# A two-layer graph attention kernel: the second layer's mask added on VectorE with the row maxima, low halves of the first layer's probabilities on GpSimd, and a new order of the steps

**Profile.** The page is one execution under the profiler, slowest core; times in us unless marked ns, Lnnn a source line. Parts: engine busy times, 40 slices in busy tenths (PEclk is TensorE's granted clock), DMA queues, the critical chain, the costliest instruction groups (busy, mean ns, idle before and its releaser), DMA issues. The chain is left out here.

```text
span 2390.2 us, 80704 instructions
## 1 busy us (share of the span) xinstructions
PE 2282.8 (96%) x30272; PEld 1849.5 (77%) x30272; DVE 2108.4 (88%) x3979; ACT 2118.1 (89%) x5963; POOL 1718.8 (72%) x1879
## 2 busy tenths in 40 slices
PE   3899999999999999999999999999999999999984
PEld 2678778788788788788887877877877878888863
DVE  4789989999999998999999998998998999999963
ACT  4699989999999999999999999999999999999973
POOL 5467767777777777777777777777776777777763
PEclk7999999999999999999999999999999999999997
DMA  6456756756756756756666765675675675685653
GB/s 166 85 92 115 134 104 120 133 112 113 142 107 113 138 108 112 138 108 116 134 117 108 133 123 107 128 129 105 124 129 108 121 142 104 114 141 107 110 94 67
DMA packets 950372, 280.83 MB, mean 117 GB/s; under 512 B 879073, under 2 KB 949473, under 8 KB 949986
## 3 DMA queue, kind: packets, MB, share of 16 engines
q1 hardware_dynamic: 948128, 275.42, 62.6%
q10 hardware_dynamic: 1858, 0.27, 0.1%
HBM read 40.12 MB, written 16.78 MB: 24 GB/s over the span
## 5 line engine op out<-in xcount | busy, mean ns | idle before, releaser
L970 DVE TENSOR_TENSOR pm<-pT,bank 128x4096 f16<-128x4096 f16 x256 | 573.5, 2280 | 8.3 <-DMA pT<-p0h 8.2
L470 PE MATMUL bank<-wv,xT 128*128 128x512 f16 (+1 forms) x2304 | 450.5, 346 | 0.0
L766 ACT ACTIVATE bank<-bank,p_nmax 128x128 f32<-128x128 f32 x1024 | 356.9, 371 | 28.8 <-DVE p_nmax L956 25.3
L470 PEld LDWEIGHTS bank<-wv,xT 128*128 128x128 f16 x2304 | 221.0, 98 | 179.0 <-issue 19.3
L1200 POOL TENSOR_TENSOR h<-h_f,h 128x512 f16<-128x512 f32 (+1 forms) x257 | 294.6, 1167 | 88.5 <-ACT h L740 88.3
L470 PE MATMUL bank<-yT,w 128*128 128x256 f16 x3072 | 356.9, 273 | 0.0
L470 PE MATMUL bank<-w,h 128*128 128x256 f16 x3072 | 345.6, 272 | 2.7 <-POOL h L1200 2.7
L1200 POOL TENSOR_TENSOR x_rows<-x,x_rows 128x512 f16<-128x512 f32 x128 | 148.2, 1158 | 270.4 <-ACT x_rows L809 157.8
L755 ACT ACTIVATE p<-p,p_nmax 128x128 f32<-128x128 f32 x1024 | 337.0, 436 | 0.8
L470 PEld LDWEIGHTS bank<-yT,w 128*128 128x128 f16 x3072 | 295.5, 98 | 41.2
L470 PEld LDWEIGHTS bank<-w,h 128*128 128x128 f16 x3072 | 295.9, 98 | 36.2 <-issue 2.8
(11 more groups left out here) (107 smaller groups left out, 4859.9 us busy)
## 6 DMA issues: line engine op xcount, KB each, us to landing
x_sb<-in_x_dram SPq DMA_DIRECT2D x64, 256.0 KB, 3.0
adj_i<-in_adj_dram SPq DMA_DIRECT2D x128, 128.0 KB, 2.8
out_dram<-x2b SPq DMA_DIRECT2D x64, 256.0 KB, 2.9
xT<-x_rows SPq DMA_TRANSPOSE x128, 3.2
pT<-p0h SPq DMA_TRANSPOSE x128, 4.6
oT<-o_rows SPq DMA_TRANSPOSE x128, 3.2
pT<-p1h SPq DMA_TRANSPOSE x128, 5.0
pm<-in_L_gnn_Wv_dram SPq DMA_DIRECT2D x4, 256.0 KB, 6.3
```

What stands on the lines that cost most here:

```text
L470: last = nc.tensor.matmul(o, l, r, start=(first and k == 0), stop=(final and k == len(todo) - 1))
L766: last = nc.scalar.activation(ps(f"s0_{r}")[:, at:at + P], ps(f"s0_{r}")[:, at:at + P], ACT.Exp, bias=p0_nmax[:, r, g, c:c + 1], accum_out ...
L970: V_.tensor_tensor(pm0[g][:, s], pT0[g][:, s].unsqueeze(1).broadcast_to([P, REL, HEADS, P]), edges[:, g].unsqueeze(2).broadcast_to([P, REL ...
```

**Old kernel.**

- median of three runs: 2392.83 us (2391.24 to 2400.36)
- the profiled execution: 2393.2 us, span 2390.2 us
- TensorE busy: 2282.8 us, 96% of the span
- ScalarE busy: 2118.1 us, 89%
- VectorE busy: 2108.4 us, 88%
- GpSimd busy: 1718.8 us, 72%
- DMA, mean of 16 engines: 117 GB/s
- TensorE's granted clock, mean: 0.984 (1.00 in most of the middle, 0.50 from 30 to 36 us)

**Task.**

```python
# layer 0
q, k = heads(src @ Wq + bq), heads(src @ Wk + bk)
attn = softmax(q @ k.T / sqrt(32))
for r in range(4):                                   # four edge types
    out += (attn * (adj_matrix == r)) @ heads(src @ Wv[r] + bv[r])
x = ln(src + out @ Wo + bo, g1, beta1)
x = ln(x + gelu(x @ W1 + b1) @ W2 + b2, g2, beta2)
# layer 1
q, k, v = heads(x @ Wq), heads(x @ Wk), heads(x @ Wv)
e = q @ k.T
e = where(e >= 0, e, 0.2 * e)
attn = softmax(where(adj > 0, e, -9e15))
h = layernorm(attn @ v, g1, b1)
out = layernorm(concat(h, x) @ Wffn.T, g2, b2) + x
```

**Change tried.**

- **Mask.** The identity matmuls are gone. `no_edge` writes NEG/ALPHA or 0 as f32 in place over the loaded adjacency `adj1_i`. `max_1` is now a `tensor_tensor_reduce`: it reads a score bank and the mask, writes their sum to `p1` in SBUF and takes the row maximum by the accumulator, four instructions of 128 columns for each bank. The semaphore `p1_max` frees the banks. Prelu works on `p1` in SBUF; a Prelu of the 16 maxima (`leaky_max_1`) and a negation on VectorE (`negated_max_1`) come ahead of the exponentials.
- **First layer's probabilities.** `exp_0` writes to two SBUF buffers `p0` in turn, and frees the bank. `probs_low_0` moves from VectorE to GpSimd. `exp_0` of row r waits for the low half of row r - 2.
- **Order.** All five lists and the bank table are new. The value biases are put down in two visits of two matmuls.
- **The first steps.** Pair 1's rows are loaded earlier, W1 and W2 are loaded from ScalarE's queue and split before the first q is read out, Wo becomes one of the later weights, and GpSimd's folding of the gain and its weight splitting come behind the first low halves.

```diff
+    ("o0_0", 1, 2, "o0_added", 2, 1),
+    ("s1_0", 5, 4, "p1_max", 4, 1),
+    ("s1_1", 0, 4, "p1_max", 4, 2),
+    ("s1_2", 2, 4, "p1_max", 4, 3),
+    ("s1_3", 3, 4, "p1_max", 4, 4),
+    ("o0_1", 6, 2, "o0_added", 2, 2),
...
+    ("v0_0", 2, 1, "v0_lo", 4, 1),
+    ("v0_1", 4, 1, "v0_lo", 4, 2),
+    ("o1_1", 3, 5, "o1_scaled", 2, 2),
...
                 def load_adj1(m):
                     if past(m):
-                        sp.wait_ge(S["adj1_mask"], m)
+                        sp.wait_ge(S["p1_max"], 4 * m)
...
-                    pe.wait_ge(S["adj1_mask"], m + 1)
-                    for r in range(ROWS):
-                        nc.tensor.matmul(ps(f"s1_{r}")[:], ident16[:], neg_mask[:].unsqueeze(2).broadcast_to([P, G, C, P]),
-                                         start=True, stop=False)
...
                 def leaky_1(m, r):
-                    act.wait_ge(S["s1_ps"], m + 1)
...
-                    nc.scalar.activation(p1[:, r].rearrange("p g c j -> p (g c j)"), ps(f"s1_{r}")[:], ACT.Prelu,
-                                         alpha=ALPHA).then_inc(S["s1_leaky"], 1)
+                    act.wait_ge(S["p1_max"], 4 * m + r + 1)
+                    rows = p1[:, r].rearrange("p g c j -> p (g c j)")
+                    nc.scalar.activation(rows, rows, ACT.Prelu, alpha=ALPHA).then_inc(S["s1_leaky"], 1)
+
+                def leaky_max_1(m):
+                    act.wait_ge(S["p1_max"], 4 * m + 4)
+                    if past(m):
+                        act.wait_ge(S["p1_nmax"], m)
+                    nc.scalar.activation(p1_lmax[:], p1_max[:], ACT.Prelu, alpha=ALPHA).then_inc(S["p1_lmax"], 1)
...
+                    if past(4 * m + r - 1):
+                        act.wait_ge(S["p0_lo"], 4 * m + r - 1)
                     act.wait_ge(S["p0_max"], 4 * m + r + 1)
...
                 def max_1(m, r):
...
+                    for g in range(G):
+                        for c in range(C):
+                            at = (g * C + c) * P
+                            last = V_.tensor_tensor_reduce(out=p1[:, r, g, c], in0=ps(f"s1_{r}")[:, at:at + P], in1=neg_mask[:, g],
+                                                           scale=1.0, scalar=LOWEST, op0=ALU.add, op1=ALU.max,
+                                                           accum_out=p1_max[:, r, g, c:c + 1])
+                    last.then_inc(S["p1_max"], 1)
+
+                def negated_max_1(m):
+                    dve.wait_ge(S["p1_lmax"], m + 1)
+                    if past(m):
+                        dve.wait_ge(S["p1_exp"], 4 * m)
+                    V_.tensor_scalar(p1_nmax[:], p1_lmax[:], -1.0, None, ALU.mult).then_inc(S["p1_nmax"], 1)
...
                 def first_weights_high():
+                    load_weight(act, "w1")
+                    load_weight(act, "w2")
...
+                    if m == 0 and name == "k0":
+                        later_weights_high(later_parts[0:2])
...
+                def probs_low_0(m, r):
+                    pool.wait_ge(S["p0_hi"], 4 * m + r + 1)
+                    low(p0h[:, :, 1, :, r], p0[r % 2][:], p0h[:, :, 0, :, r]).then_inc(S["p0_lo"], 1)
+                    if m == 0 and r == ROWS - 1:
+                        fold_gain()
+                        later_weights_low(0, 6)
```

More of the change, by code:

```diff
@@ L25 @@
 BANKS = 8
-CONSTANTS = 10
+CONSTANTS = 9
 DEPTH = 7
@@ L160, in build @@
         p1h = sb("p1h", [G, 2, C, ROWS, P], F16)
+        p0 = [sb(f"p0_{u}", [G, C, P]) for u in range(2)]
         p0_nmax = sb("p0_nmax", [ROWS, G, C])
@@ L174, in build @@
         p1_nmax = sb("p1_nmax", [ROWS, G, C])
+        p1_max, p1_lmax = (sb(n, [ROWS, G, C]) for n in ("p1_max", "p1_lmax"))
         pT1 = sb("pT1", [G, 2, HEADS, P], F16)
@@ L221, in build @@
         at = place("wk0", stage0, at, KC, D)
-        at = place("wo0", stage0, at, KC, D)
         at = place("wv0", stage0, at, KC, V)
+        at = place("wo0", x2[X2R - 1][:].rearrange("p g d -> p (g d)"), 0, KC, D)
         at = place("w1", p1_flat, 0, KC, FF)
@@ L448, in _ @@
                 sp.dma_start(g1_row1, row(a["L1_gnn_g1"])).then_inc(s_ends, 16)
-                rows_from_x(1)
-                for name in ("w1", "w2", "wq1", "wk1", "wv1"):
+                for name in ("wo0", "wq1", "wk1", "wv1"):
                     load_weight(sp, name)
@@ L651, in steps @@
                     if live(n - 3):
-                        feed_forward(n - 3)
+                        hidden(n - 3, 0)
+                        hidden(n - 3, 1)
+                        hidden(n - 3, 2)
+                    if live(n - 4):
+                        queries_keys_1(n - 4, "k1", wk1)
+                        queries_keys_1(n - 4, "q1", wq1)
+                    if live(n - 2):
+                        attend_0(n - 2, 0)
+                    if live(n - 4):
+                        scores_1(n - 4)
@@ L653, in steps @@
+                    if live(n - 2):
+                        attend_0(n - 2, 1)
+                    if live(n - 3):
+                        hidden(n - 3, 3)
+                    if live(n - 1):
+                        scores_0(n - 1)
+                    if live(n - 5):
+                        attend_1(n - 5, 0)
                     if live(n - 1):
                         value_biases_0(n - 1, (0, 1))
+                        values_0(n - 1, 0)
+                    if live(n - 5):
+                        attend_1(n - 5, 1)
@@ L1161, in steps @@
                     if live(n):
[L1162 to L1171 removed]
+                        max_0(n, 3)
+                        values_low_0(n, 0)
                     if live(n - 4):
                         attention_normed_1(n - 4)
[L1174 to L1175 removed]
+                    if live(n - 2):
+                        no_edge(n - 2)
+                    if live(n - 1):
+                        residual_0(n - 1)
+                    if live(n - 3):
+                        negated_max_1(n - 3)
+                    if live(n - 1):
+                        statistics("y0", n - 1)
+                        aggregate("y0", n - 1)
+                        centred_gained("y0", g1_row, n - 1)
+                    if live(n):
+                        values_low_0(n, 1)
+                    if live(n - 1):
+                        rows_x1(n - 1)
+                    if live(n):
+                        values_low_0(n, 2)
+                    if live(n - 2):
+                        residual_ff(n - 2)
+                        statistics("f", n - 2)
+                        aggregate("f", n - 2)
+                        centred_gained("f", g2_row, n - 2)
+                        rows_x2(n - 2)
+                    if live(n):
+                        values_low_0(n, 3)
+                    if live(n - 3):
+                        values_low_1(n - 3)
                 V_.memset(p0_sum[:], 0.0).then_inc(s_scaled, 1)
@@ L1212, in fold_gain, with later_weights_low @@
                     low(ffn_rows[:, 1], by_column, ffn_rows[:, 0]).then_inc(s_fold, 1)
-                def later_weights_low():
-                    for n, (name, tile) in enumerate(later_parts):
-                        pool.wait_ge(s_hi1, n + 1)
+                def later_weights_low(first, end):
+                    for n, (name, tile) in enumerate(later_parts[first:end]):
+                        pool.wait_ge(s_hi1, first + n + 1)
                         low(tile[:, 1], staged[name], tile[:, 0]).then_inc(s_lo1, 1)
```

409 lines of the change are left out of this document (179 added, 230 removed).

**Effect.** Change in run time: -1.2%.

The changed kernel takes 2364.12 us (median of four runs, 2361.97 to 2368.15) against 2392.38 us of the kernel before on the same chip: a ratio of 0.9879, 95% interval 0.9863 to 0.9896, 28 us less. The forecast was 2356 us with 2344 to 2376 as its own range.

What follows compares the result with a forecast made beforehand. TensorE was taken as the bound, at 35.59 us a step. New step: 34.65 + 0.23 stall + 0.15 waits = 35.03; 2393.2 - 58 x 0.56 - 5 = 2356 us, own range 2344 to 2376, with rivals 2335 to 2437.

Steps and rivals of the forecast that it cites:

- The mask, -0.96 + 0.1: TensorE, per step: removing the mask matmuls saves 0.96 us; 0.1 returns as passage from 128-row blocks to scores.
- The biases, +0.21 + 0.1: TensorE, per step: two bias visits of two, 0.27 us each, cost 0.21 more than one of four, plus 0.1 passage.
- The couple, t = 0.27: VectorE: one 128-column masked maximum with its accumulator read takes 0.27 us, 0.20 plus 0.07; limits 0.20 and 0.36.
- the stall of 0.23: TensorE waits 0.23 us a step for VectorE's last maximum, ahead of the second half of second-layer attention.
- rival 1: No such TensorE stall, t at 0.25 or less: step 34.80 us, 2342 us in all; chance 0.13.
- The window: End of second-layer scores to second half of that attention: TensorE has 6.55 us, VectorE needs 2.46 + 16t; stall above t = 0.256.
- the value biases for the third, with more room: TensorE's value biases wait for VectorE's third bank of maxima, with more room than the second attention half; no size given.
- VectorE's step, 32.3 us: VectorE's whole work per step: 32.3 us, with 4.3 for couples and 0.2 for a negation, below TensorE's 34.65.
- Low halves hidden on GpSimd: Four first-layer probability low halves of 1.158 us raise GpSimd from 26.4 to 31.0 us a step, hidden under 35.
- Rival 4: TensorE is freed, but nearly full ScalarE and GpSimd cannot follow: step 35.6 us, 2389 us in all; chance 0.12.
- Old waits to 0.15: TensorE's waits, mostly for second-layer transposed probabilities, fall from 0.39 to 0.15 us a step.
- Head and tail, -5: First and last steps together -5 us: head -6 (from -14 to +8), tail -3 for mask visits and +4 for its chain.

Runs made afterwards that it cites:

- the pad: Changed kernel with four 512-column identity matmuls put back on TensorE ahead of the second layer's scores; 2415.8 us, 1.0083 of the kernel before.
- the run inside: Changed kernel with three more 512-column maxima on VectorE ahead of the fourth bank's masked maxima; 2433.3 us, 1.0159 of the kernel before.
- the run outside: Changed kernel with three more 512-column maxima on VectorE behind the third bank of first-layer values; 2452.8 us, 1.0245 of the kernel before.
- The edit of the tail: Changed kernel with W1 and W2 loaded later, and the last pair's negated maxima, exponentials and halves rearranged; 2358.9 us, 0.9848 of the kernel before.

**Why the forecast was right, and where not.**

The time fell inside the forecast's own range, but two errors stood against each other: the step came out 0.08 us better than forecast (35.03 against 34.95, 5 us in all), and the ends about 17 us worse. Together that is the profiled execution, 12 us above the forecast; the median lies 4 us lower. That the time fell into the range is in part luck: the range had been given for t from 0.26 to 0.29, and t was 0.21; the longer ends brought the time back into it.

- **TensorE sets the pace.** Right; four matmuls more cost 0.86 us of its own a step.
- **The mask, -0.96 + 0.1.** Right, the pad shows both numbers.
- **The biases, +0.21 + 0.1.** What failed here is the scaling of the head's visit of two to full clock, 0.27 us. It is 0.32, and the visit of four before was as long, so the cost is by the visit: +0.41. The sum is then -0.86 + 0.41 = -0.45, exactly from 35.19 to 34.74; the forecast had -0.55.
- **The couple, t = 0.27.** 0.21, the lower end: the accumulator's read hides wholly. The reasoning from neighbours (0.20 for 128 columns) was right, the 0.07 added for the read was not. So the stall of 0.23 is absent, and in the step it is rival 1 that happened. The estimate of 319 ns after the Trainium skill ("VectorE: DVE Perf Modes", section on the TRN2 errata) is 50% above the distance. For the instruction alone the same rule gives (120 + 128)/0.96 = 258 ns, an estimate, and its length is 285 ns. What the chain here pays is the distance.
- **The window.** Its mechanism holds from both sides, with a room of 0.60 us by the run inside. But "the value biases for the third, with more room" was wrong: the third bank's last couple ends at 1211.76 and its read with it, the biases start at 1212.24. Counted as the forecast counts (TensorE 1.75 + 1.31 + 1.11 + 0.61 + 0.10 = 4.88 us, VectorE 0.14 + 0.34 + 0.34 + 0.79 + 0.25 = 1.86 and 12 couples), this window decides from t = 0.252 us, slightly before the other's 0.256. And "the window is what counts" was too narrow, as the run outside showed.
- **VectorE's step, 32.3 us.** 274.66/300 x 34.95 = 32.0. The couples take 0.9 less than counted; the negation, counted at 0.2, takes 0.74 on average, and the norm's two instructions (L1055) go from 608 to 805 ns each. The norm's 805 ns come from the low halves that were moved, since it takes 406 without them on GpSimd: a cost of the move that the forecast did not name. The negation's 0.74 do not, since it takes 0.86 without them; it meets the low half of the second layer's attention, as the last section shows.
- **Low halves hidden on GpSimd.** Right, and needed: GpSimd has 266.82/300 x 34.95 = 31.1 us a step, as forecast, and on VectorE they cost 70 us in the better of two placings.
- **ScalarE 33.3 us, hidden.** 33.1, and half a microsecond more is hidden as well. Rival 4 falls.
- **Old waits to 0.15.** 34.95 - 34.74 = 0.21, from 35.60 - 35.19 = 0.41. Which of the new places took half of these waits away, 0.20 of the 0.65 us that a step gained, no run shows.
- **Head and tail, -5.** This is the term with the largest error. The head was put at -6 with up to +8 "since the weights also crowd the DMA"; it was that end: +5.9 us at pair 0's last product, of which the two weights' place is 5.7. The tail was put at +1: it is +7.7. Its +4 for the chain of maxima is +6.8, from 30.7 to 37.5 us between the last pair's second-layer scores and its last product: it counted the work and not what stands ahead of the negation in VectorE's list. The edit of the tail took 2.6 us of this back; where the rest lies is open.

**What to carry to other kernels.**

When an engine takes over the release of buffers, list every buffer that it releases with the date at which the pacing engine wants it; time to spare as a sum says little: here the same 1.8 us a step cost 66 or 84 us by where the next date was. Price a small group of matmuls in another tiling by the visit, not by the matmul (here up to four in a visit). Look at the first and last steps apart: an order that is good in the middle can put the last pair behind work of the one before.

**What the runs showed of the hardware.**

- A 128-column `tensor_tensor_reduce` from PSUM with its accumulator's read repeats every 0.21 us; with 0.34 at 256 columns and 0.60 at 512 (an addition and a maximum that read PSUM too) that is 1 ns a column and 0.08 us fixed. The read, 83 ns long, adds nothing.
- TENSOR_SCALAR of VectorE from SBUF to SBUF can take several times its own length, by what GpSimd runs beside it. The norm's, of 256 columns, takes 608 ns on average before, 805 after, and 406 with the first layer's low halves away from GpSimd. GpSimd's load alone does not give this: it is busy for 72% of the span before and for 71% in the run with 406 ns. The negation of 16 columns takes 738 ns on average, and 0.17 us at 2327.11, where GpSimd is idle. In the middle it ends when an instruction of GpSimd ends (1222.19 and 1222.17 us):

```profile
L973 DVE TENSOR_SCALAR p_nmax<-p_lmax 128x16 f32<-128x16 f32 x64 | 47.2, 738 | 0.0
...
1221.35 0.84 DVE L973 TENSOR_SCALAR p_nmax<-p_lmax 128x16 f32<-128x16 f32 x1
...
1221.01 1.16 POOL L1217 TENSOR_TENSOR o_rows<-o,o_rows 128x512 f16<-128x512 f32 x1 [0.89 <-ACT o_rows L854]
```

The Trainium skill ("SBUF — State Buffer", Who interferes with whom) says that `tensor_scalar` can use the port pair that VectorE shares with GpSimd, and that whoever comes second waits for the whole of the other's instruction. The trace agrees: the negation starts 0.34 us after GpSimd's low half and ends 0.02 us behind it, and a step later the two ends are 1256.95 and 1256.92 us.

- One bias matmul of 32 rows and 512 columns, two and four take the same time to the next start, 0.32, 0.32 and 0.33 us, at a granted clock of 1.00.
